# Attention scores in full-height matmuls with masked keys, or in row matmuls of 32 partitions each

## What was changed

Each head gets its own 32 partitions (8 dimensions times 3 split parts, two maxima rows and zeros), for q and for k, in one tile `qk` of two halves, which the same three copies per group fill. Score matmuls then contract over 32 partitions, with two heads issued one after the other on different partitions and into different banks. The masked copies `km` and the zeroing of the maxima rows go. The maximum is subtracted by a second matmul (`below` by `top`) into the same PSUM region. The causal mask of the maxima is added by one 512-column matmul per head that covers four diagonal blocks; the blocks off the diagonal follow as two further pieces, and VectorE combines the two maxima. Pieces for maxima and for exponentials take turns in three buffers of two banks each; ScalarE takes two heads in one instruction (6 per group, where there were 12), and VectorE gets 6 pieces per group where there were 8.

```diff
--- before.py
+++ after.py
@@ -67,11 +67,10 @@
 TABLE = (("iota", W), ("below", 2 * (NS + NE)), ("prior", 2 * (NS + NE)), ("own", 2 * NE), ("own_prior", 2 * NE), ("fulls", NE),
          ("tile", NQ), ("minus_w", NQ), ("slot", NQ * KC), ("spare", KC), ("expert", NE), ("rest", NE), ("lane", 1), ("chunk", 2))
 
-MAX_ORDER = (0, 3, 1, 2)
-
-
-
-MROW = 3 * P // 4
+PAIRS = (1, 0)
+APARTS = (((0, 0, P), (1, P, P), (2, 2 * P, P), (3, 3 * P, P)), ((1, 0, P), (2, P, 2 * P)), ((3, 0, 3 * P),))
+MAX_AT = ((0, 1), (2, None), (3, 4), (5, None))
+EXP_AT = ((0, None), (1, 2), (3, None), (4, 5))
 
 NORM_AT = ((9, 1), (10, 1), (11, 0), (11, 1), (12, 0), (12, 1))
 LG_SUM_AT = (15, 1)
...
@@ -370,23 +360,25 @@
             return ctx.enter_context(nc.semaphore(name))
 
         idb = sb("idb", [P, P], BF16)
-        maskb = sb("maskb", [P, P], BF16)
+        maskb = sb("maskb", [P, NC, P], BF16)
         xq = sb("xq", [P, S])
         xv = sb("xv", [P, S])
         rot = sb("rot", [P, 2, S])
         rsum = sb("rsum", [P, 2, S])
         den = sb("den", [P, 4, S], F32R)
-        qk = sb("qk", [P, NG + 2, S], F32R)
-        km = sb("km", [P, NG, 4, S], F32R)
+        qk = sb("qk", [P, 2, NG, S], F32R)
+        top = sb("top", [P, 2, S], F32R)
+        below = sb("below", [P, P], F32R)
         idr = sb("idr", [P, P], F32R)
         vaug = sb("vaug", [P, NC, NH, 32])
         pexp = sb("pexp", [P, 2, 4, SEGW])
...
@@ -464,19 +453,14 @@
                     if (which := group_after(t, g, 3)) is not None:
                         lag, to = which
                         if later(t, lag):
-                            after(b_done, 48 * (t + lag - 1) + 12 * to + 12)
-                        if later(t, lag) or to >= 2:
-                            after(km_dve, 4 * (t + lag) + to - 1)
-                            after(km_pool, 4 * (t + lag) + to - 1)
-                            after(km_act, 8 * (t + lag) + 2 * to - 2)
+                            after(b_done, 24 * (t + lag - 1) + 6 * to + 6)
                         elif to == 0:
                             after(stacks_ready, 1)
                         if to == 0:
                             after(rope_lo, 2 * (t + lag + 1))
                         rows = slice(32 * to, 32 * to + 32)
-                        step = NG + to % 2 - to
                         for r, (first, apart) in enumerate(((1, 1), (0, 2), (1, 2))):
-                            sp.dma_start(qk[32 * r:32 * r + 32, to:to + step + 1:step, :].bitcast(F32),
+                            sp.dma_start(qk[r:P:4, :, to, :].bitcast(F32),
                                          den[rows, first:first + apart + 1:apart, :].bitcast(F32)).then_inc(fill[to], 16)
 
...
@@ -505,13 +489,13 @@
             nc.gpsimd.memset(maskb[:], 0.0)
             nc.gpsimd.memset(rmax2[:].bitcast(F32), 0.0)
             nc.gpsimd.memset(vaug[:], 0.0)
-            nc.gpsimd.memset(qk[:, 0:NG, :].bitcast(F32), 0.0)
+            nc.gpsimd.memset(qk[:].rearrange("p w g n -> p (w g n)").bitcast(F32), 0.0).then_inc(stacks_ready, 1)
             pool.drain()
             nc.gpsimd.affine_select(out=idb[:], in_=idb[:], compare_op=ALU.not_equal, fill=1.0, base=0,
                                     pattern=[[-1, P]], channel_multiplier=1)
             nc.gpsimd.memset(vaug[:, :, :, 8:9], 1.0)
             nc.gpsimd.affine_select(out=maskb[:], in_=maskb[:], compare_op=ALU.is_ge, fill=NEG, base=0,
-                                    pattern=[[-1, P]], channel_multiplier=1).then_inc(ready, 1)
+                                    pattern=[[0, NC], [-1, P]], channel_multiplier=1).then_inc(ready, 1)
 
             def place(t, at):
...
@@ -528,18 +512,6 @@
                     pool.wait_ge(rope_hi, 2 * n + w + 1)
                     nc.gpsimd.tensor_tensor(den[:, 3 * w, :], rsum[:, w, :], den[:, 1 + w, :].bitcast(F32),
                                             ALU.subtract).then_inc(rope_lo, 1)
-                if u == 2 and k == 0 and (which := group_after(t, g, 3)) is not None:
-                    lag, to = which
-                    pool.wait_ge(fill[to], 48 * (t + lag + 1))
-                    nc.gpsimd.tensor_tensor(km[:, to, 2, :], qk[:, NG + to % 2, :].bitcast(F32),
-                                            heads[:, 2:3].to_broadcast([P, S]), ALU.mult).then_inc(km_pool, 1)
-                if u == 1 and k == 0 and (which := group_after(t, g, 3)) is not None and later(t, which[0]):
-                    lag, to = which
-                    pool.wait_ge(b_done, 48 * (t + lag - 1) + 12 * to + 12)
-                    pool.sem_inc(pool_step, 1)
-                    pool.drain()
-                    nc.gpsimd.memset(qk[MROW:P, to, :].bitcast(F32), 0.0).then_inc(zeroed, 1)
-                    pool.drain()
                 if has(t, 0) and at in SPLIT_AT:
...
@@ -569,11 +541,13 @@
 
             def mask(t, s):
 
-                pool.wait_ge(b_exp, 48 * t + 3 * s + 3)
+                g, u = divmod(s, 4)
+                head = (u + 2) % 4
+                pool.wait_ge(b_exp, 24 * t + 6 * g + 3 * (u // 2) + 3)
                 pool.sem_inc(pool_step, 1)
                 for i, next_i in ((0, 1), (3, 2)):
                     first, apart = SEG[i], SEG[next_i] - SEG[i]
-                    blk = pexp[:, s // 4 % 2, s % 4, first:first + 2 * apart].rearrange("p (b n) -> p b n", b=2)[:, :, 0:P]
+                    blk = pexp[:, g % 2, head, first:first + 2 * apart].rearrange("p (b n) -> p b n", b=2)[:, :, 0:P]
                     nc.gpsimd.affine_select(out=blk, in_=blk, compare_op=ALU.is_ge, fill=0.0, base=0,
                                             pattern=[[0, 2], [1, P]], channel_multiplier=-1).then_inc(p_masked, 1)
@@ -589,15 +563,15 @@
 
         @block.scalar
         def _(act):
-            def exponentials(t, s, k):
-
-                g, u = divmod(s, 4)
-                act.wait_ge(b_done, 48 * t + 3 * s + k + 1)
-                if k == 0 and u == 0 and (g > 1 or later(t, 0)):
+            def exponentials(t, g, b):
+
+                act.wait_ge(b_done, 24 * t + 6 * g + b + 1)
+                if b == 0 and (g > 1 or later(t, 0)):
                     act.wait_ge(pv_done, 4 * t + g - 1)
-                blocks = BSTEPS[k]
+                jp, k = PAIRS[b // 3], b % 3
+                blocks, bank = BSTEPS[k], 2 * ((2 * b + 1) % 3)
                 first, width = SEG[blocks[0]], sum(S - P * i for i in blocks)
-                nc.scalar.activation(pexp[:, g % 2, u, first:first + width], ps[:, 3 + k, 0:width],
+                nc.scalar.activation(pexp[:, g % 2, 2 * jp:2 * jp + 2, first:first + width], ps[:, bank:bank + 2, 0:width],
                                      ACT.Exp, scale=SCALE).then_inc(b_exp, 1)
 
@@ -609,12 +583,6 @@
                         for g in range(NG):
                             act.wait_ge(fill[g], 48 * n)
                     nc.scalar.activation(den[:, 1 + w, :], rsum[:, w, :], ACT.Copy).then_inc(rope_hi, 1)
-                if s % 4 in (2, 3) and k == 0 and (which := group_after(t, s // 4, 3)) is not None:
-                    lag, g = which
-                    j = 2 * (s % 4) - 3
-                    act.wait_ge(fill[g], 48 * (t + lag + 1))
-                    nc.scalar.activation(km[:, g, j, :], qk[:, NG + g % 2, :].bitcast(F32), ACT.Copy,
-                                         scale=heads[:, j:j + 1]).then_inc(km_act, 1)
                 if has(t, 0) and at == V_AT:
                     act.wait_ge(v_done, t + 1)
@@ -633,7 +601,9 @@
                     g = M_AT[at]
                     count = 4 * (t + (g == 0)) + g + 1
                     act.wait_ge(m_tr, count)
-                    nc.scalar.activation(qk[MROW:P, g, :], ps[MROW:P, MISC, :], ACT.Copy).then_inc(m_out, 1)
+                    if count > 2 if isinstance(count, int) else True:
+                        act.wait_ge(b_done, 6 * (count - 2))
+                    nc.scalar.activation(top[:, g % 2, :], ps[:, MISC, :], ACT.Copy).then_inc(m_out, 1)
 
             def body(t):
                 for s in range(16):
...
@@ -664,42 +633,54 @@
         def _(pe):
             pe.wait_ge(loaded, 16)
 
-            def maxima(t, s, k):
-                if (step := maxima_of(t, s, k)) is None:
+            def maxima(t, g, a):
+                if (which := group_after(t, g, 2)) is None:
                     return
-                lag, g, jp, i, number = step
-                if number % 4 == 0:
-                    if jp == 0:
-                        pe.wait_ge(km_dve, 4 * (t + lag) + g + 1)
-                    else:
-                        pe.wait_ge(km_pool, 4 * (t + lag) + g + 1)
-                    pe.wait_ge(km_act, 8 * (t + lag) + 2 * g + jp + 1)
-                    if jp == 0 and later(t, lag):
-                        pe.wait_ge(zeroed, 4 * (t + lag - 1) + g + 1)
-                if later(t, lag) or number >= 2:
-                    pe.wait_ge(a_max, 32 * (t + lag) + number - 1)
-                width = P * (i + 1)
```

(149 more changed lines are left out.)

## The computation

```python
def _L0_attn_ref(x, Wq, Wk, Wv, Wo):
    ...
    q = split_heads(x @ Wq.T)
    k = split_heads(x @ Wk.T)
    v = split_heads(x @ Wv.T)
    cos, sin = _rope_tables(s)
    q = _apply_rope(q, cos, sin)
    k = _apply_rope(k, cos, sin)
    scores = jnp.einsum('bhqd,bhkd->bhqk', q, k) / jnp.sqrt(jnp.float32(D_K))
    causal = jnp.tril(jnp.ones((s, s), dtype=bool))
    scores = jnp.where(causal, scores, jnp.float32(-1000000000.0))
    probs = jax.nn.softmax(scores, axis=-1)
    attn = jnp.einsum('bhqk,bhkd->bhqd', probs, v)
    attn = attn.transpose(0, 2, 1, 3).reshape(b, s, D_MODEL)
    return attn @ Wo.T
```

## The kernel as it stood

| | before |
|---|---|
| median time of 3 runs | 836.75 us (834.69 to 839.14) |
| profiled execution, its own time | 836.36 us |
| its span in the trace | 834.5 us |
| busy: TensorE matmuls / weight loads | 718.0 / 520.4 us |
| busy: VectorE / ScalarE / GpSimd | 574.7 / 525.8 / 479.5 us |

### Profiler output for the unedited kernel

How to read it: one execution, slowest core, us unless ns; L and a number is a source line. 1 busy time by engine, 2 the same in 40 slices (tenths; PEclk the granted TensorE clock), 3 DMA queues, 4 the chain that set the end, 5 groups by cost and what they waited for, 6 DMA issues and landing times. The chain is left out here.

```text
span 834.5 us, 16060 instructions
## 1 busy us (share of the span) xinstructions
PE 718.0 (86%) x4873; PEld 520.4 (62%) x4873; DVE 574.7 (69%) x1605; ACT 525.8 (63%) x1078; POOL 479.5 (57%) x677
## 2 busy tenths in 40 slices
PE   4899999999999999999997688889999999987700
PEld 1566665655656656566664465688788888876600
DVE  2777777777777776767772666758878778775536
ACT  1176756666566667576665576438788787876504
POOL 5265645655555546564544755552788788887520
PEclk8699999999999999999998989999999999999955
DMA  3412214225242061421601700082576675665343
GB/s 107 94 34 73 56 31 129 57 78 95 50 119 64 19 152 35 122 57 31 141 1 58 245 15 1 13 301 77 139 185 156 170 183 152 172 178 145 70 114 101
DMA packets 52902, 83.86 MB, mean 100 GB/s; under 512 B 10561, under 2 KB 35009, under 8 KB 47841
## 3 DMA queue, kind: packets, MB, share of 16 engines
q1 hardware_dynamic: 38160, 42.58, 19.7%
q0 software_dynamic: 14672, 40.43, 18.3%
HBM read 51.51 MB, written 18.90 MB: 84 GB/s over the span
## 5 line engine op out<-in xcount | busy, mean ns | idle before, releaser
L600 ACT ACTIVATE pexp<-ps 128x512 f32<-128x512 f32 (+1 forms) x384 | 194.1, 528 | 133.2 <-PE ps L701 129.6
L819 DVE TENSOR_REDUCE rmax<-ps 128x2 f32<-128x256 f32 (+3 forms) x256 | 207.8, 820 | 85.6 <-PE ps L688 81.7
L577 POOL TENSOR_SCALAR_AFFINE_SELECT pexp<-pexp 128x256 f32<-128x256 f32 x256 | 98.1, 407 | 174.1 <-ACT pexp L600 170.9
L701 PE MATMUL ps<-qk,km 128*128 128x512 f32 (+3 forms) x512 | 177.4, 392 | 1.6 <-ACT pexp L600 1.5
L684 PE MATMUL ps<-km,qk 128*128 128x128 f32 (+3 forms) x512 | 133.6, 343 | 7.3 <-DVE rmax L819 4.6
L701 PEld LDWEIGHTS ps<-qk,km 128*128 128x128 f32 x512 | 89.5, 193 | 78.1 <-ACT pexp L600 61.8
L1565 DVE TENSOR_TENSOR hl<-h,hh 128x256 fp32r<-128x256 f32 (+1 forms) x180 | 90.2, 517 | 33.9 <-ACT hh L1193 31.3
L1104 POOL DMA_INDIRECT accd<-early_sb,idx x58 | 96.1, 1656 | 28.7 <-issue 15.9
L684 PEld LDWEIGHTS ps<-km,qk 128*128 128x128 f32 x512 | 88.3, 195 | 21.5 <-DVE rmax L819 9.0
L715 PE MATMUL ps<-pexp,vaug 128*32 128x512 f32 (+3 forms) x1024 | 95.7, 448 | 2.4 <-POOL pexp L577 2.4
L1094 POOL DMA_INDIRECT xg<-xd,idx x58 | 60.7, 1046 | 33.1 <-DVE idx L1540 17.3
(11 more groups left out here) (228 smaller groups left out, 1580.3 us busy)
## 6 DMA issues: line engine op xcount, KB each, us to landing
qk<-den SPq DMA_DIRECT2D x96, 128.0 KB, 2.4
wd<-w_own SPq DMA_DIRECT2D x8, 1024.0 KB, 6.7
w_stage<-w SPq DMA_DIRECT2D x18, 256.0 KB, 6.2
xq<-xT SPq DMA_DIRECT2D x8, 256.0 KB, 3.2
xv<-xT SPq DMA_DIRECT2D x8, 256.0 KB, 2.9
xres<-xr SPq DMA_DIRECT2D x8, 256.0 KB, 2.9
xd<-xn SPq DMA_DIRECT2D x8, 256.0 KB, 4.3
accd<-early_sb SPq DMA_DIRECT2D x8, 256.0 KB, 3.6
```

Of the source, the lines that this page charges most:

```text
L577: nc.gpsimd.affine_select(out=blk, in_=blk, compare_op=ALU.is_ge, fill=0.0, base=0, pattern=[[0, 2], [1, P]], channel_multiplier=-1).then_ ...
L600: nc.scalar.activation(pexp[:, g % 2, u, first:first + width], ps[:, 3 + k, 0:width], ACT.Exp, scale=SCALE).then_inc(b_exp, 1)
L701: last = nc.tensor.matmul(ps[:, 3 + k, at:at + S - P * i], km[:, g, u, P * i:P * (i + 1)], qk[:, g, P * i:S], start=(at == 0), stop=True, ...
L819: nc.vector.tensor_reduce(rmax[:, g % 2, i, 2 * jp:2 * jp + 2], scores, AX.X, ALU.max).then_inc(a_max, 1)
```

## Measured

New time over old: 1.2757, so slower.

The changed kernel takes 1068.15 us (median of 4 runs, 1059.30 to 1071.98), the kernel before 836.31 us beside it: ratio 1.2757, 95% interval 1.2712 to 1.2803. It is slower by 232 us, outside the predicted range.

What follows compares the result with a forecast made beforehand. It took TensorE to set the attention's pace, busy 95.5 of 100 us. Savings of 1.25 and 0.3 less 0.4 gave 1.15 us by 32 groups, about 37 us, taken as 32: 805 us, range 778 to 868.

Steps and rivals of the forecast that it cites:

- pricing the new columns at the old clock: TensorE in attention: a further 512-column matmul costs some 0.25 us; exponents 2.5, maxima 2.5, mask 1.0 us a group.
- pairs run side by side: Score matmuls on TensorE: row pairs overlap, so maxima fall to 1.25 us, exponents stay at 2.5; saves 1.25 us a group.
- the sign of the waits: TensorE's waits for ScalarE to free a bank: fewer, larger ScalarE instructions cut them, perhaps saving 0.3 us a group.
- later masking: Attention: masking two heads after the last exponential returns some 0.4 us a group.
- the length of a group: Attention: four steps, at 8.53 us for three, make about 11.4 us a group and 364 us for 32 groups.
- The way to the other side: TensorE: weight loads queue or pairs don't overlap; a group some 1.3 us longer, 878 us; chance of slower 0.36.

## Looking back

### Why the prediction was wrong

**The main cause: the score matmuls over 32 partitions lost TensorE its full clock.** In the attention the granted clock fell from 1.00 (2.4 GHz) to 0.53 and 0.50 between 300 and 500 us (1.2 GHz nearly throughout), with TensorE still busy for 90 to 92 us of 100. When the kernel before was given 32 partitions in its score matmuls and nothing else was changed, it went from 839 to 1176 us, at a clock of 0.50 with TensorE busy for 100 us of 100. When the changed kernel was given 64 partitions a matmul, with the same columns and instructions, it went from 1068 to 961 us (its scores are then sums of two heads', so this is a test and no remedy).

**The step that failed: pricing the new columns at the old clock.** The prediction charged 0.25 us for each further 512 columns, from rows at full clock, and took that clock over without asking whether it would stay. A group of four heads was to get 1.15 us shorter. The attention came out 221 us longer, or 6.9 us for each of its 32 groups: TensorE was busy for 171 us more and idle for 50 more. Its busy share only fell from 95 to 89 per cent; the clock went all the same. At full clock the changed kernel's pair of 512 columns took 0.50 us, at half clock 0.79. The Trainium skill, page "TensorE: Matmul & The Clock Gate", part 1, says that "the default state is throttled, and activity releases the throttle", and names 1.2 and 2.4 GHz. The trace agrees on these two levels, 0.50 and 1.00 (values between are means over both). It adds that a TensorE which the profile shows as busy without a gap can stand at the lower one: 100 of 100 us at 0.50, with 32 partitions in the kernel before.

**Right: pairs run side by side.** The prediction took a row pair for about the price of one matmul. Two of 512 columns took 0.50 us at full clock, where two full-height ones took 0.68 and a single one 0.505 on average. The Trainium skill, same page, part 3, states that matmuls on different row groups run at the same time; the trace agrees, with 0.50 against 0.68 us.

**Wrong: the sign of the waits.** The prediction put shorter waits at 0.3 us saved a group and later masking at 0.4 returned, a loss of 3 us in all. The 14.3 us per 100 that it read as waits for ScalarE were the weight loader's, and matmuls covered them: the matmuls themselves waited 1.5 us for ScalarE in the whole attention, so there was little to shorten. In truth the new order opened holes: VectorE took reductions ahead of small products that TensorE needed sooner, and weight loads waited 43 us for those, where they had waited 7. Giving VectorE TensorE's order brought 52 us at 32 partitions (1068 to 1016 us) and 66 us at 64 (961 to 894 us).

**Also misread, without weight in the sum: the length of a group.** The prediction took three steps of 8.53 us for typical and came to 11.4 us a group and 364 us in all; the kernel before took 437.6 us from 22 us to its last value matmuls, or 13.7 a group.

**The way to the other side was the wrong one too.** The prediction feared weight loads that queue, or pairs that don't overlap, and came to 878 us; the kernel took 1068 for another reason. Pairs overlapped, and two loads for different row groups took 0.19 us at full clock (in the run with 64 partitions) where two full-height ones had taken 0.30.

**The sum.** Of the 232 us lost, 64 partitions a matmul in place of 32 take off 107, and VectorE's order another 66, in part through the clock, which rose with it from 0.864 to 0.915 over the span. Some 58 us over the kernel before are left with both, and their cause is open. In the attention TensorE is then idle for 68 us, where it was for 23 in the kernel before, and busy for 431, where it was for 414, so most of what is left is waiting. The clock there is 0.915 over the span, not 0.947, and two waits in that run's trace are candidates that weren't tried: the value matmuls' loads wait 24.5 us for GpSimd's masks, which now come only after a whole pair of heads (before: 3.1 us), and loads stand idle ahead of row matmuls that follow other shapes (last section). Whether the 32-partition kernel would win at a held full clock was not shown: added full-height matmuls raised its clock from 0.703 to 0.832 over the span, but the 1076 us were no better than the 1068 without them.

### What to carry to other kernels

Cutting matmuls to fewer partitions can change how long TensorE takes for the same columns, as it did here: read the granted clock of the stretch first, and price a row-tiled version at both levels. A quick test is to cut the partitions of the existing matmuls and look at the clock before anything is rewritten. When pieces are reordered on one engine, put the small operations that it waits for into the same order on the others.

### Hardware that was not expected

- A TensorE busy for 100 of 100 us at a granted clock of 0.50 (32 partitions in the kernel before), while the same kernel over 128 partitions had 1.00. In the changed kernel with 64 partitions, two matmuls at a time, the clock was 0.76 to 0.84 between 200 and 400 us (0.90 to 0.93 with VectorE's order changed as well), and with 128 it was 0.98.
- Two weight loads of 128 columns for different row groups took 0.19 us at full clock, two full-height ones 0.30.
- The weight loader stood idle ahead of the row matmuls for the maxima, with nothing that the profile shows to wait for, for 58.4 us (101 times) in the changed kernel with 64 partitions and 12.4 us (46 times) in that with 128. The clock alone doesn't explain it: with 64 partitions and VectorE's order changed, at a clock of 0.915 over the span, it was still 51.2 us. The Trainium skill, page "TensorEngine Tiling (Array Packing)", key properties, says that a change of tiling mode drains the engine; 58.4 against 12.4 us fits it, but matmuls overlap part of that idle time, and what it cost was not measured.
